# Cross attention and a gated feed-forward layer on one core: finer weight flags in the first tile, and tile 1's attention inputs issued by ScalarE's queue

## The chip, the cores and the metric

One Trainium2 chip, one core of it. The metric is the device time of one execution in microseconds (us), lower is better. A profile is one execution recorded by the hardware profiler; its span runs from the first to the last instruction, so its times and the time of a run differ a little.

## What is computed

For each of 8 batch rows of 256 tokens with 256 channels: layer norm, cross attention with a causal and a padding mask, residual; then layer norm, a gated layer of 1024 units, two hidden layers of 1024 with Gelu, a projection back to 256, residual. All weights of the feed-forward part are ternary with one scale for each output.

```python
    x = x + xattn(layernorm(x), ctx, ctx, mask)      # softmax(q k^T * 256**-0.5, causal, padded) v
    h = layernorm(x)
    h = silu(h @ w1.T * w1_s) * (h @ w2.T * w2_s)     # 256 -> 1024
    h = gelu(h @ h1.T * h1_s)                         # 1024 -> 1024
    h = gelu(h @ h2.T * h2_s)                         # 1024 -> 1024
    x = x + h @ w3.T * w3_s                           # 1024 -> 256
```

## The kernel before

**Tiles.** Two batch rows make a tile of 512 tokens (`TOK`); there are four tiles, 0 to 3. A tile goes through four stages on TensorE: gate and up (`gate_and_up`, line 945), first hidden layer and second hidden layer (`hidden`, line 971, eight output chunks of 128 units each, sixteen matmuls per chunk), and the projection (`down`, line 990). Activations are split in a high and a low part, so each product is two matmuls. While tile t is in its hidden layers, the attention of tile t+1 is computed between the chunks: `scores` in front of the second hidden layer, `turn_probs` behind three of its chunks, `attend` behind five, `turn_rows` in front of `down`.

**Weights.** The weights are 22 pieces of 128 x 1024 floats (512 KB): 0 to 3 gate and up, 4 to 11 the first hidden layer, 12 to 19 the second, 20 and 21 the projection. A chunk of a hidden layer uses one piece. SyncE first copies a piece inside memory (`stage`), and after that copy has landed loads it (`load_piece`). Pieces 0 to 5 are also loaded directly (`load_raw`) for the first tile. SyncE's queue holds all of this in one order, `for at, n in enumerate(order)`, with the stage of a later piece issued behind each load, and between them the loads for tile 1: `load_queries`, `load_query_cols` (the queries transposed, 512 KB), `load_keys` (context columns, two of 256 KB), `load_mask` (256 KB in the core), `load_values` (context rows, 512 KB).

**Flags.** Whether a piece can be multiplied in the fast one-pass float32r form is found out at run time: ScalarE sums the low halves of its words (`test_piece`, line 420, into `low_sums`), one test behind the other. A flag covers a range of pieces: TensorE adds their sums over the partitions (`sum_flag`, line 1009, a matmul with ones), VectorE reduces the result to one number (`take_flag`, line 736), and TensorE reads it and branches between two copies of the product code (`segment`). `FLAG_ENDS` says where the ranges end. HID2A covers pieces 12 to 16, LAST covers all. `sum_flag(HID2A)` stands in front of the eighth chunk of the first hidden layer.

**ScalarE in tile 0.** Behind each Gelu `(layer, chunk)` stand the piece tests of the table `after`. Behind Gelu (0, 2) stands `store_means`, which writes the scaled row means of tile 1 (2 KB) to memory by ScalarE's own DMA queue, and behind Gelu (0, 3) `spread_means`:

```python
            def spread_means(t):
                act.wait_ge(mean_stored, 16 * t)
                act.dma_start(work[:, 0:TOK], means_d[t].rearrange("p r -> (p r)").partition_broadcast(P)
                              ).then_inc(mean_loaded, 16)
```

VectorE's `centre` (line 597) subtracts these means from the transposed queries behind the split of chunk (0, 6); it waits for the transposed queries and for the spread. `scores(1)` wait for `centre`.

Of the kernel before, what the change touches and what calls it, by code (L numbers as in the profile page):

```python
# [18 lines left out]
I32 = mybir.dt.int32  # L19
# [5 lines left out]
P = 128  # L25
BATCH, SEQ, EMB, HID = 8, 256, 256, 1024
PAIR = 2
TOK = PAIR * SEQ
TILES = BATCH // PAIR
ROWS = TOK // P  # L30
EC = EMB // P
HC = HID // P
KEYS = P + SEQ
# [7 lines left out]
GU_P = 2 * EC * HID // PIECE  # L41
H_P = HC * HID // PIECE
DOWN_P = HC * EMB // PIECE
PIECES = GU_P + 2 * H_P + DOWN_P
# [3 lines left out]
HID2_CHUNKS = ((0, 3), (3, 5), (5, 8))  # L48


GATE_UP_A, GATE_UP_B, HID1A, HID1B, HID1C, HID2A, LAST = range(7)
FLAG_ENDS = (2, 4, 7, 9, 12, 17, PIECES)
FLAG_PIECES = (*zip((0, *FLAG_ENDS), FLAG_ENDS[:-1]), (0, PIECES))
RAW = 6
RING = 6
# [3 lines left out]
def xattn_ffn(nc, x, x_cols_d, ctx_rows_d, ctx_cols_d, mask_d, weights_d, scales_d, down_scale_d, out):  # L59
# [5 lines left out]
    with stack:  # L65
# [15 lines left out]
        ctx_rows = sb("ctx_rows", [P, ROWS, EMB])  # L81
# [149 lines left out]
        @block.sync  # L231
        def _(sp):
            def load_queries(t):

                for b in range(PAIR):
                    rows = slice(2 * b, 2 * b + 2)
                    sp.dma_start(x_in[:, rows], x[t, b]).then_inc(x_loaded[b], 16)

            def load_keys(t):
                for b in range(PAIR):  # L240
                    sp.dma_start(ctx_cols[:, b], ctx_cols_d[t, b]).then_inc(ctx_cols_in[b], 16)

            def load_mask(t):
                sp.dma_start(mask[:, :, P:KEYS].bitcast(I32), mask_d[t].partition_broadcast(P)).then_inc(mask_loaded, 16)

            def load_values(t):
                sp.dma_start(ctx_rows[:], ctx_rows_d[t]).then_inc(ctx_rows_in, 16)

            def load_query_cols(t):

                sp.dma_start(q_cols[:], x_cols_d[t].rearrange("b p c t -> p b c t")).then_inc(x_cols_in, 16)

            def load_next(t):

                sp.wait_ge(x_attn_done, ROWS * t)
                load_queries(t)
                load_keys(t)
                load_mask(t)
                load_values(t)
                load_query_cols(t)  # L260

            def stage(n):
                sp.dma_start(staged_d[n], weights_d[n]).then_inc(staged[n], 16)

            def load_piece(n):
                sp.wait_ge(staged[n], 16)
                sp.dma_start(weights[:, n].bitcast(F32), staged_d[n]).then_inc(loaded[n], 16)  # L267

            def store(t):
                for r in range(ROWS):  # L270
                    sp.wait_ge(result_done, ROWS * t + r + 1)
                    sp.dma_start(out_v[t][:, r], residual[:, r]).then_inc(out_stored, 16)

            def load_raw(n):
                sp.dma_start(raw_pieces[n], weights_d[n]).then_inc(raw_in[n], 16)

            load_queries(0)
            load_keys(0)
            sp.wait_ge(x_loaded[0], 16)
            load_values(0)  # L280
            load_raw(0)
            load_raw(1)
            stage(RAW)
            sp.dma_start(scales[:], scales_d).then_inc(scales_in, 16)
            sp.wait_ge(first_scores[3], 1)
            load_raw(2)
            stage(RAW + 1)
            sp.wait_ge(first_probs_turned[3], 1)
            load_raw(3)
            sp.wait_ge(first_attended[3], 1)  # L290
            load_raw(4)
            load_raw(5)
            order = (*range(RAW, PIECES), *range(RAW))

            for at, n in enumerate(order):
                if n == 0:
                    sp.wait_ge(hid_mm, RAW - GU_P)
                load_piece(n)
                if at + 2 < PIECES:
                    stage(order[at + 2])  # L300
                if n == FLAG_PIECES[HID1A][1]:
                    sp.dma_start(down_scale[:], down_scale_d.partition_broadcast(P)).then_inc(down_scale_in, 16)
                    sp.wait_ge(x_attn_done, ROWS)
                    load_queries(1)
                if n == FLAG_PIECES[HID2A][0] + 1:
                    sp.wait_ge(hid_mm, RAW - GU_P)
                    load_query_cols(1)
                    load_keys(1)
                    load_mask(1)
                if n == FLAG_PIECES[HID2A][1]:  # L310
                    load_values(1)
            for t in range(TILES - 2):
                load_next(t + 2)
                store(t)
            for t in range(TILES - 2, TILES):
                store(t)
            sp.wait_ge(out_stored, 16 * ROWS * TILES)
# [95 lines left out]
        def _(act):  # L413
            def test_piece(n):

                act.wait_ge(raw_in[n] if n < RAW else loaded[n], 16)
                if n:
                    act.wait_ge(low_summed, n)
                low = (raw_pieces[n] if n < RAW else weights[:, n]).bitcast(U16)[:, 0:2 * PIECE:2]
                nc.scalar.activation(test_out, low, ACT.Copy, accum_out=low_sums[:, n:n + 1]  # L420
                                     ).then_inc(low_summed, 1)

            def store_means(t):

                act.wait_ge(mean_made, t)
                act.dma_start(means_d[t], mean_scaled[:]).then_inc(mean_stored, 16)
# [90 lines left out]
            def tile(t, tests=None, more=True):  # L517
                tests = tests or {}
                first_layer(t, tests.get("first layer", []))
                for layer in range(2):  # L520
                    for c in range(HC):
                        gelu(t, layer, c)
                        if (layer, c) == (0, 1):
                            set_residual(t)
                        for n in tests.get((layer, c), []):
                            test_piece(n)
                        if more and (layer, c) == (0, 2):
                            store_means(t + 1)
                        if more and (layer, c) == (0, 3):
                            spread_means(t + 1)  # L530
                        if more and (layer, c) == (0, HC - 1):
                            exponentials(t + 1)
                if more:
                    split_xn(t + 1)
                    load_table(1, ACT.Silu)

            def load_table(n, function):
# [28 lines left out]


            tests = {"first layer": list(range(*FLAG_PIECES[HID1A]))}
            after = ((0, 0), (0, 0), (0, 1), (0, 1), (0, 2), (0, 3), (0, 4), (0, 4), (0, 5), (0, 5), (0, 6), (0, 7),
                     (1, 0), (1, 1), (1, 2))  # L570
            for n, at in zip(range(FLAG_PIECES[HID1B][0], PIECES), after, strict=True):
                tests.setdefault(at, []).append(n)
            tile(0, tests)
# [6 lines left out]
        def _(dve):  # L580
# [200 lines left out]
            def tile(t, more=True):  # L781
                first_layer(t)
                for layer in range(2):
                    for c in range(HC):
                        at = (layer, c) if more else None
                        for flag, before in ((HID1B, (0, 2)), (HID1C, (0, 4)), (HID2A, (0, 7)), (LAST, (1, 4))):
                            if t == 0 and at == before:
                                take_flag(flag)
                        if at == (0, 1):
# [90 lines left out]
        def _(pe):  # L880
# [115 lines left out]
            def segment(flag, products):  # L996

                pe.wait_ge(flag_ready, flag + 1)
                value = pe.value_load(seg_flags[0:1, flag:flag + 1].bitcast(I32), min_val=0, max_val=2**31 - 1)
                with pe.If(value == 0):  # L1000
                    products(F32R)
                with pe.Else():
                    products(F32)

            def sum_flag(flag):

                first, end = FLAG_PIECES[flag]
                pe.wait_ge(low_summed, end)
                nc.tensor.matmul(flag_bank(flag), ones[:], low_sums[:, first:end], start=True, stop=True
                                 ).then_inc(flag_mm, 1)  # L1010

            def first_tile():
# [37 lines left out]
                hid1(HID1C, 7)  # L1050
                pe.wait_ge(flag_ready, HID2A + 1)
                scores(1)
                hid2(HID2A, 0, 1, 2)
                for b in range(PAIR):
                    turn_probs(1, b)
                hid2(HID2A, 3)
                pe.wait_ge(probs_evac[1], 1)
                sum_flag(LAST)
                hid2(HID2A, 4)
                pe.wait_ge(flag_ready, LAST + 1)  # L1060
                for b in range(PAIR):
                    attend(1, b)
                segment(LAST, all_tested)

            def all_tested(dt):

                hidden(0, 1, (5, 6, 7), dt)
                turn_rows(1)
                down(0, dt)
                for t in range(1, TILES - 1):  # L1070
                    tile(t, dt)
                tile(TILES - 1, dt, more=False)
# [147 lines left out]
```

## Time and profile before

| | |
|---|---|
| time, median of 3 runs | 373.06 us (372.48 to 374.2) |
| the profiled execution | 373.91 us |
| its span | 372.1 us |
| mean granted clock of TensorE | 0.991 |
| TensorE (PE) busy | 362.0 us, 97% |
| VectorE (DVE) busy | 178.4 us, 48% |
| ScalarE (ACT) busy | 146.9 us, 39% |
| GpSimd (POOL) busy | 33.9 us, 9% |

How to read it: PE are TensorE's matmuls, PEld its weight loads, SP is SyncE, SPq and ACTq are DMA issues in SyncE's and ScalarE's queues. L971 is line 971 of the kernel before. Times count from the start of the span. Busy matmuls overlap each other in the timeline, so the step from one start to the next is what a matmul costs. q1 is the queue on which SyncE's DMAs run, q10 that of ScalarE's.

### The profile page before, as it was taken

To read this page: it belongs to the slowest core of one execution; us is meant where nothing else is said; L and a number is where in the kernel's file an instruction comes from. 1 tells how busy PE (TensorE), PEld (TensorE's weight loads), DVE (VectorE), ACT (ScalarE), POOL (GpSimd) and SP (SyncE) were. 2 spreads that over 40 slices of the span, in tenths; PEclk is the share of its full clock that TensorE was granted. 3 is DMA by queue.
4 is the path that set the end of the run, shared out by engine and by line. 5 is a ranking of instruction groups with operands and counts; after the bars stand their busy time and mean duration, and the time that the engine had idled before them with its cause. 6 is when DMAs were issued, how large, how long until landed. Compare 5 with 4: busy or idle time off the path is not lost.

```text
span 372.1 us, 4712 instructions
## 1 busy us (share of the span) xinstructions
PE 362.0 (97%) x1782; PEld 305.7 (82%) x1782; DVE 178.4 (48%) x403; ACT 146.9 (39%) x247; POOL 33.9 (9%) x59
## 2 busy tenths in 40 slices
PE   8899995999999999999999999999999999999996
PEld 7688884888898888888889888888889888888886
DVE  4857432343665753434555763263455663232334
ACT  5798844473143642162032643134113563112120
POOL 7540103000100004000010005000010000000000
PEclk9999998799999999999999999999999999999999
DMA  7898899999641000000161000000000000000001
GB/s 243 287 351 345 286 339 352 339 350 321 199 145 56 4 0 28 2 0 0 30 227 58 1 0 17 13 0 2 0 0 31 28 3 0 0 0 2 0 2 60
DMA packets 12739, 38.33 MB, mean 103 GB/s; under 512 B 2115, under 2 KB 5061, under 8 KB 12357
## 3 DMA queue, kind: packets, MB, share of 16 engines
q1 hardware_dynamic: 11840, 37.12, 28.3%
q10 hardware_dynamic: 868, 0.80, 0.7%
q8 instruction: 21, 0.34, 0.4%
q14 instruction: 10, 0.07, 0.1%
HBM read 35.80 MB, written 13.64 MB: 133 GB/s over the span
## 4 chain that ended last, share of the span: by engine, by line
PE 85%; DMA 12%; DVE 1%; issue 1%; SPq 1%; POOL 0%; ACT 0%; DVEq 0%; POOLq 0%
PE ring L971 56%; PE ring L945 12%; DMA weights_staged<-in_weights 11%; PE ring L990 8%; PE att L898 2%; PE att L917 2%; DMA weights<-weights_staged 1%; PE ring L1096 1%; PE att L888 1%; PE att L906 1%; SPq L267 0%; PE att L1123 0%; PE ring L1123 0%; PE ring L1105 0%; DVE x_attn L711 0%
## 5 line engine op out<-in xcount | busy, mean ns | idle before, releaser
L971 PE MATMUL ring<-h_hi,weights 128*128 128x512 f32 x512 | 202.4, 395 | 0.4 <-ACT act L514 0.2
L971 PE MATMUL ring<-h_lo,weights 128*128 128x512 f32 x512 | 200.6, 392 | 0.0
L971 PEld LDWEIGHTS ring<-h_hi,weights 128*128 128x128 f32 x512 | 97.0, 189 | 20.6 <-ACT act L514 0.3
L971 PEld LDWEIGHTS ring<-h_lo,weights 128*128 128x128 f32 x512 | 96.9, 189 | 20.1
L514 ACT ACTIVATE act<-ring,scales 128x512 f32<-128x512 f32 x64 | 44.1, 689 | 158.0 <-PE ring L971 158.0
L762 DVE CAST h_hi<-act 128x512 fp32r<-128x512 f32 x64 | 27.7, 433 | 150.4 <-ACT act L514 139.9
L654 DVE TENSOR_TENSOR h_lo<-act,h_hi 128x512 fp32r<-128x512 f32 x96 | 66.2, 689 | 2.6
L945 PE MATMUL ring<-xn_hi,weights 128*128 128x512 f32 (+1 forms) x140 | 51.6, 375 | 0.2 <-DVE xn_lo L730 0.2
L945 PE MATMUL ring<-xn_lo,weights 128*128 128x512 f32 (+1 forms) x140 | 51.1, 371 | 0.0
L502 ACT ACTIVATE gate<-ring,scales 128x512 f32<-128x512 f32 x32 | 22.1, 690 | 33.9 <-PE ring L945 33.9
L751 DVE SCALAR_TENSOR_TENSOR act<-ring,scales,gate 128x512 f32<-128x512 f32 x32 | 24.0, 750 | 17.2 <-PE ring L945 15.6
L990 PE MATMUL ring<-weights,h_hi 128*128 128x256 f32 x128 | 31.1, 285 | 0.0
L990 PE MATMUL ring<-weights,h_lo 128*128 128x256 f32 x128 | 30.9, 283 | 0.0
L945 PEld LDWEIGHTS ring<-xn_hi,weights 128*128 128x128 f32 x140 | 26.3, 188 | 5.3 <-POOL weights L390 0.6
L945 PEld LDWEIGHTS ring<-xn_lo,weights 128*128 128x128 f32 x140 | 26.4, 188 | 4.4
L990 PEld LDWEIGHTS ring<-weights,h_lo 128*128 128x128 f32 x128 | 24.6, 192 | 0.0
L990 PEld LDWEIGHTS ring<-weights,h_hi 128*128 128x128 f32 x128 | 24.6, 192 | 0.0
L492 ACT ACTIVATE h_hi<-act 128x512 fp32r<-128x512 f32 x32 | 20.1, 627 | 1.9 <-DVE act L751 1.9
L420 ACT ACTIVATE scaled<-weights 128x1024 bf16<-128x1024 uint16 x16 | 16.8, 1052 | 6.8 <-DMA weights<-weights_staged 6.6
L356 POOL TENSOR_SCALAR var_eps<-mean_var 128x4 f32<-128x4 f32 (+2 forms) x12 | 2.4, 201 | 133.2 <-DVE mean_var L589 130.7
L775 DVE TENSOR_TENSOR scaled<-ring,down_scale 128x256 f32<-128x256 f32 x16 | 6.8, 423 | 12.0 <-PE ring L990 12.0
L357 POOL TENSOR_TENSOR rstd<-var_eps,minus_half 128x4 f32<-128x4 f32 (+2 forms) x12 | 9.8, 815 | 1.0
(128 smaller groups left out, 215.6 us busy)
## 6 DMA issues: line engine op xcount, KB each, us to landing
weights_staged<-in_weights SPq DMA_DIRECT2D x22, 512.0 KB, 6.8
weights<-weights_staged SPq DMA_DIRECT2D x22, 512.0 KB, 5.4
x_in<-in_x SPq DMA_DIRECT2D x8, 256.0 KB, 2.9
ctx_cols<-in_ctx_cols SPq DMA_DIRECT2D x8, 256.0 KB, 5.4
ctx_rows<-in_ctx_rows SPq DMA_DIRECT2D x4, 512.0 KB, 6.8
out_dram<-residual SPq DMA_DIRECT2D x16, 128.0 KB, 1.7
turned<-in_x_cols SPq DMA_DIRECT2D x3, 512.0 KB, 8.3
mask<-in_mask SPq DMA_DIRECT2D x3, 256.0 KB
```

The lines of the kernel that those rows point to most:

```text
L357: return nc.gpsimd.tensor_tensor(rstd[:, cols], var_eps[:, cols], minus_half[:, cols], op=ALU.pow)
L420: nc.scalar.activation(test_out, low, ACT.Copy, accum_out=low_sums[:, n:n + 1]).then_inc(low_summed, 1)
L492: nc.scalar.activation(h_hi[0][:, c], act32[:, c % 3], ACT.Copy).then_inc(hi_done, 1)
L502: nc.scalar.activation(gate[:, c % 2], ring[2 * c % RING][:], ACT.Silu, scale=gate_scale[:, c:c + 1]).then_inc(gate_done, 1)
L514: nc.scalar.activation(act32[:, n % 3], ring[(2 * HC + HC * layer + c) % RING][:], ACT.Gelu, scale=scale[:, c:c + 1]).then_inc(gelu_done, 1)
L654: nc.vector.tensor_tensor(h_lo[buf][:, c], act32[:, n % 3], h_hi[buf][:, c].bitcast(F32), op=ALU.subtract).then_inc(split, 1)
L751: nc.vector.scalar_tensor_tensor(out=act32[:, c % 3], in0=ring[(2 * c + 1) % RING][:], scalar=up_scale[:, c:c + 1], in1=gate[:, c % 2], op ...
L762: nc.vector.tensor_copy(h_hi[buf][:, c], act32[:, n % 3]).then_inc(hi_made, 1)
L898: ins = nc.tensor.matmul(att[b][:, cols], q_cols[:, b, c, q * P:(q + 1) * P], ctx_cols[:, b, c, 0:(q + 1) * P], start=(c == 0), stop=(c == ...
L945: ins = nc.tensor.matmul(bank[:, toks], w, part[:, k, toks].bitcast(dt), start=(k == 0 and part is xn_hi), stop=(k == EC - 1 and part is x ...
L971: ins = nc.tensor.matmul(bank[:], w, part[:, k].bitcast(dt), start=(k == 0 and part is h_hi[src]), stop=(k == HC - 1 and part is h_lo[src]))
L990: ins = nc.tensor.matmul(bank[:, 0:EMB], part[:, k, r * P:(r + 1) * P].bitcast(dt), w, start=(k == 0 and part is h_hi[0]), stop=(k == last ...
```

## The change

There are nine flags instead of seven. HID2A ends with piece 13, HID2B covers 14 to 16, HID2C 17 to 19, and LAST covers all. TensorE sums and reads them between the chunks of the second hidden layer, and the last three chunks run in a segment of HID2C, not of LAST. The tests are placed one to three Gelus later from piece 14 on. SyncE stages three pieces ahead, not two; down_scale is loaded behind the last piece in place of behind piece 7. The transposed queries, the context columns, the mask and the values of tile 1 leave SyncE's order, with a wait for two hidden chunks that stood in front of them, and are issued by ScalarE behind the Gelu and the tests of (0, 1).

```diff
-GATE_UP_A, GATE_UP_B, HID1A, HID1B, HID1C, HID2A, LAST = range(7)
-FLAG_ENDS = (2, 4, 7, 9, 12, 17, PIECES)
+GATE_UP_A, GATE_UP_B, HID1A, HID1B, HID1C, HID2A, HID2B, HID2C, LAST = range(9)
+FLAG_ENDS = (2, 4, 7, 9, 12, 14, 17, 20, PIECES)
...
+            stage(RAW + 2)
             sp.wait_ge(first_attended[3], 1)
...
+            ahead = 3
...
-                if at + 2 < PIECES:
-                    stage(order[at + 2])
+                if at + ahead < PIECES:
+                    stage(order[at + ahead])
                 if n == FLAG_PIECES[HID1A][1]:
-                    sp.dma_start(down_scale[:], down_scale_d.partition_broadcast(P)).then_inc(down_scale_in, 16)
                     sp.wait_ge(x_attn_done, ROWS)
                     load_queries(1)
-                if n == FLAG_PIECES[HID2A][0] + 1:
-                    sp.wait_ge(hid_mm, RAW - GU_P)
-                    load_query_cols(1)
-                    load_keys(1)
-                    load_mask(1)
-                if n == FLAG_PIECES[HID2A][1]:
-                    load_values(1)
+                if n == PIECES - 1:
+                    sp.dma_start(down_scale[:], down_scale_d.partition_broadcast(P)).then_inc(down_scale_in, 16)
...
+            def load_attention_inputs(t):
+
+                act.dma_start(q_cols[:], x_cols_d[t].rearrange("b p c t -> p b c t")).then_inc(x_cols_in, 16)
+                for b in range(PAIR):
+                    act.dma_start(ctx_cols[:, b], ctx_cols_d[t, b]).then_inc(ctx_cols_in[b], 16)
+                act.dma_start(mask[:, :, P:KEYS].bitcast(I32), mask_d[t].partition_broadcast(P)).then_inc(mask_loaded, 16)
+                act.dma_start(ctx_rows[:], ctx_rows_d[t]).then_inc(ctx_rows_in, 16)
...
                         for n in tests.get((layer, c), []):
                             test_piece(n)
+                        if t == 0 and (layer, c) == (0, 1):
+                            load_attention_inputs(1)
                         if more and (layer, c) == (0, 2):
                             store_means(t + 1)
...
-            after = ((0, 0), (0, 0), (0, 1), (0, 1), (0, 2), (0, 3), (0, 4), (0, 4), (0, 5), (0, 5), (0, 6), (0, 7),
-                     (1, 0), (1, 1), (1, 2))
+            after = ((0, 0), (0, 0), (0, 1), (0, 1), (0, 2), (0, 3), (0, 4), (0, 6), (0, 7), (0, 7), (1, 0), (1, 1),
+                     (1, 2), (1, 3), (1, 4))
...
-                        for flag, before in ((HID1B, (0, 2)), (HID1C, (0, 4)), (HID2A, (0, 7)), (LAST, (1, 4))):
+                        for flag, before in ((HID1B, (0, 2)), (HID1C, (0, 4)), (HID2A, (0, 7)), (HID2B, (1, 1)),
+                                             (HID2C, (1, 4)), (LAST, (1, 7))):
...
-                hid2(HID2A, 0, 1, 2)
+                hid2(HID2A, 0)
+                pe.wait_ge(maxed, ROWS)
+                sum_flag(HID2B)
+                hid2(HID2A, 1)
+                hid2(HID2B, 2)
                 for b in range(PAIR):
                     turn_probs(1, b)
-                hid2(HID2A, 3)
+                hid2(HID2B, 3)
                 pe.wait_ge(probs_evac[1], 1)
-                sum_flag(LAST)
-                hid2(HID2A, 4)
-                pe.wait_ge(flag_ready, LAST + 1)
+                sum_flag(HID2C)
+                hid2(HID2B, 4)
+                pe.wait_ge(flag_ready, HID2C + 1)
                 for b in range(PAIR):
                     attend(1, b)
+                hid2(HID2C, 5, 6)
+                pe.wait_ge(x_attn_done, 2 * ROWS)
+                sum_flag(LAST)
+                hid2(HID2C, 7)
                 segment(LAST, all_tested)
 
             def all_tested(dt):
 
-                hidden(0, 1, (5, 6, 7), dt)
                 turn_rows(1)
```

## Rows read from the trace of the kernel before

**Rows 1.** The page's busy time by engine: us, share of the span, instructions.
```profile
PE 362.0 (97%) x1782; PEld 305.7 (82%) x1782; DVE 178.4 (48%) x403; ACT 146.9 (39%) x247; POOL 33.9 (9%) x59
```
**Rows 2.** The chain that ended last: start us, us, what.
```profile
58.58 4.26 DMA weights<-weights_staged
...
64.06 0.59 PE att L1009 x2
...
64.83 6.02 PE ring L971 x16
...
73.47 10.92 PE ring L971 x48
...
88.70 0.14 PE att L1009 x2
88.84 3.73 PE ring L971 x16
```
**Rows 3.** TensorE's waits from 55 to 75 us: total, times, longest.
```profile
PE att L1009 <- ACT scaled L420: 4.2, 1, 4.2
```
**Rows 4.** TensorE's timeline around two flag sums: start us, us, engine, line, what.
```profile
48.60 0.28 PE L1009 MATMUL att<-low_sums,ones 128*128 128x3 f32 x2
...
59.50 0.39 PE L971 MATMUL ring<-h_lo,weights 128*128 128x512 f32 x1
```
**Rows 5.** Windows of 1 us: engines' busy time, granted clock (PEclk), DMA share, GB/s.
```profile
62.00:63.00 1.00, 0.00 (x0) 0.00 (x0) 0.00 (x0) 0.14 (x1) 0.00 (x0) 0.76 0.33 74
...
69.00:70.00 1.00, 1.00 (x5) 0.77 (x4) 0.00 (x0) 0.00 (x0) 0.00 (x0) 0.83 1.28 524
```
**Rows 6.** ScalarE's timeline, 43 to 64 us; line 514 is the Gelu, 420 a piece's test.
```profile
43.72 1.06 ACT L420 ACTIVATE scaled<-weights 128x1024 bf16<-128x1024 uint16 x1
...
45.29 0.36 ACTq L426 DMA_DIRECT2D means<-mean_scaled  x1
...
52.17 0.33 ACTq L431 DMA_DIRECT2D work<-means  x1
52.67 0.69 ACT L514 ACTIVATE act<-ring,scales 128x512 f32<-128x512 f32 x1 [2.14 <-PE ring L971]
53.26 1.05 ACT L420 ACTIVATE scaled<-weights 128x1024 bf16<-128x1024 uint16 x1
54.21 0.19 ACT L420 ACTIVATION_READ_ACCUMULATOR scaled<-weights 128x1 f32 x1
...
63.92 0.67 ACT L514 ACTIVATE act<-ring,scales 128x512 f32<-128x512 f32 x1
```
**Rows 7.** VectorE's timeline: centring, HID2A's flag, a chunk's last subtraction, normalising.
```profile
65.69 2.25 DVE L597 SCALAR_TENSOR_TENSOR turned<-turned,work 128x256 f32<-128x256 f32 x4
67.84 0.14 DVE L736 TENSOR_REDUCE seg_flags<-att 1x1 f32<-1x5 f32 x1
...
80.35 0.69 DVE L654 TENSOR_TENSOR h_lo<-act,h_hi 128x512 fp32r<-128x512 f32 x1
...
104.29 1.38 DVE L604 TENSOR_SCALAR work<-x_attn,mean_var,rstd 128x256 f32<-128x256 f32 x4
```
**Rows 8.** SyncE's queue: the issue of tile 1's two context columns.
```profile
44.65 2.14 SPq L241 DMA_DIRECT2D ctx_cols<-in_ctx_cols  x2
```
**Rows 9.** Line 426, the store of the means, over three tiles: time to landing.
```profile
DMA to landing us min/median/max: 1.4/2.6/6.9
```
**Rows 10.** DMA from 185 to 195 us: packets, MB, share; an issue, KB, landing.
```profile
q1 hardware_dynamic: 1262, 2.36, 70.3%
...
turned<-in_x_cols SPq DMA_DIRECT2D x1, 512.0 KB, 8.3
```
**Rows 11.** DMA queues from 56 to 58 us: packets, MB, share of 16 engines.
```profile
q1 hardware_dynamic: 110, 0.77, 91.5%
q10 hardware_dynamic: 88, 0.17, 22.4%
```
**Rows 12.** Line 431, the spread of the means, over three tiles: time to landing.
```profile
DMA to landing us min/median/max: 3.0/3.0/8.0
```

## The prediction

> **What bounds the kernel now.** I read four views in this order: the busy shares, the chain that ended last, TensorE's waits, then the timelines of each engine and queue around the one wait found. TensorE is busy for 97% of the span [rows 1], and the chain from 64 us to the end is TensorE work without a gap: four matmul stages per tile, one behind the other [rows 2]. So only what stops TensorE, or adds to its work, can move the time. In the stretch around the first tile it stops once for long: 4.2 us at the flag sum of line 1009, released by ScalarE's test of a weight piece [rows 3]. That piece is 16: its load lands at 62.84 us [rows 2], while TensorE had issued the last matmul of the seventh hidden chunk at 59.50 [rows 4]. HID2A covers pieces 12 to 16, so the eighth chunk of the first hidden layer, queued behind that sum, waits for a piece that the second layer uses two chunks later.
>
> The stop costs twice. The granted clock falls to half inside 62 to 63 us, some 2.6 us after TensorE ran out of work, and comes back inside 69 to 70 us, about 4.5 us after work resumed [rows 5]. The eighth chunk's sixteen matmuls take 6.02 us where three later chunks take 10.92, or 3.64 each [rows 2]: another 2.4 us. Without the stop, scores(1) could start at 59.73 (59.50 and one matmul's issue step of 0.23) + 0.14 for a sum at full clock [rows 2] + 3.64 = 63.5 instead of 70.85 (64.83 + 6.02). That is the prize, up to 7.3 us.
>
> **The change part by part.** *The finer flag.* HID2A now ends with piece 13. Its test is the one ScalarE starts at 53.26 [rows 6], early enough for 59.73. What ends last next is VectorE: it centres the queries behind the seventh Gelu, and takes the flag. Before, that Gelu started at 63.92 [rows 6], the centring at 65.69 and the flag at 67.84, ready by 67.98 [rows 7]: 4.1 us behind the Gelu. With that Gelu at 59.9 the flag is ready at 64.0 and scores(1) start at 64.1. So the flag alone gives 70.85 - 64.1 = 6.75 us, if the centring's inputs are there.
>
> *The move to ScalarE's queue.* Five transfers (queries by columns, two of context columns, mask, values) leave SyncE's queue. SyncE saves nothing on the path: it waits for staged pieces between its loads anyway. The lookahead of three stages and the late down_scale help that stream; no test but piece 16's held TensorE, so I cost both at nothing.
>
> ScalarE issues the five when the second test behind the second Gelu is dispatched, at 43.72 [rows 6]. An issue takes 0.33 to 0.36 us there [rows 6], or 1.07 as SyncE's two context columns did [rows 8]: 1.7 to 5.4 us in all. Behind them on ScalarE stand the third Gelu and piece 11's test. HID1C's sum, which TensorE reaches at 48.60 [rows 4], needs that test, which ends 1.7 us behind the Gelu's start (as from 52.67 to 54.40 [rows 6]). It could be 2.2 us late at the worst (43.72 + 5.4 + 1.7); at the short issue time it is in time. I take nothing, since the next wait swallows it.
>
> The price is in what follows in the same queue. store_means writes 2 KB of row means to memory and spread_means, one Gelu on, waits for that store to land before it reads them back to all partitions. That wait stands on ScalarE ahead of the fifth Gelu and of piece 13's test. Before, the queue held nothing else: issued at 45.29, the spread followed at 52.17, which is the store's 6.9 us landing [rows 6, 9], and the fifth Gelu began at 52.67 when TensorE gave it work. The harm was nil. Now the store stands behind five transfers of 1.8 MB. Call the time at which it lands T.
>
> T by packets: in the third tile's loading the same five and the two query transfers were 1262 packets, 2.36 MB [rows 10]. The queries, 0.52 MB and 144 packets each in the form of the spread (the page's 868 packets on ScalarE's queue are three stores, three spreads and a few), are 288; so 974 remain. Beside SyncE's weight stream, ScalarE's queue got 88 packets through in 2 us while SyncE's got 110 [rows 11]: 44 per us. 974 packets take 22.1 us, to 65.9; the store's own 144 take 3.3 more, to 69.2. Where SyncE's queue runs dry it goes faster. I take T = 67.
>
> The Trainium skill (DMA: Bandwidth & Descriptors, Queues, rings and completion order) says that a ring is consumed in order and that an engine takes turns between the rings that have work. This speaks against the change: by it the means land last. With exact turns ScalarE's queue would get half of the 198 packets, 99 in 2 us, and T would be 43.7 + 19.7 + 2.9 = 66.3; by the row it is 69.2.
>
> Bounds of T: below, the transfers meet no competition. The last of the set landed 8.3 us after its issue [rows 10]; issued at 45.2 it lands at 53.5, and the store, 1.4 to 2.6 us on a quiet queue [rows 9], at 55 to 56. Above, the store lands as much later than its packets as it did before beyond its quiet time, 4.3 us: 69.2 + 4.3 = 73.5.
>
> From T to scores(1) there are two ways. Through the test: fifth Gelu and piece 13's test end 1.8 us after T (52.67 to 54.40 and the dispatch [rows 6]), the sum and the switch take 0.8 (64.06 to 64.83 [rows 2]), the eighth chunk runs at half clock as before, 6.02: T + 8.7. Through the means: the spread is issued at T and lands 8.0 us later beside the weight stream [rows 12]; the centring takes 2.25 (65.69 to about 67.94) [rows 7]: T + 10.3. The second ends last. With T = 67 scores(1) start at 77.4 instead of 70.85: 6.5 us lost, where 6.75 were to be had.
>
> *More segments.* The second hidden layer has eight segments where it had four, and two more flag sums: 4 x 0.09 (a chunk behind a switch takes 3.73, not 3.64) + 2 x 0.14 = 0.64 us [rows 2]. HID2B's flag is taken behind the split of the first chunk. Before, that split's last subtraction started at 80.35 and took 0.69 [rows 7]; with 0.14 for the flag it is ready at 81.2, 7.7 us after scores(1) ended at 73.47, and TensorE, two chunks and a sum on, asks for it after 7.5. So it waits at least 0.2 us; the trace shows no switch that had to follow its flag at once, the nearest had 1.7 us in hand, so at most 1.9. I take 0.4. LAST's flag comes behind the normalising at 104.29 [rows 7] and has some 0.3 us in hand: 0 to 1.4, I take 0.2. Together 1.3 us, on the path in any case.
>
> **Sum.** 6.5 + 1.3 = 7.8 us later. The profiled execution took 373.91 us, 0.85 above the median of the runs shown; 373.06 + 7.8 = 380.9, I say 381. T from 61 to 73 gives scores(1) at 71.4 to 83.4, so 1.9 to 13.9 us lost: 375 to 387.
>
> **The rivals.** 1. *The transfers drain fast* (other side: faster). The place is the store's landing on ScalarE's queue. At T = 55 to 56 the spread lands at 63 to 64, centring ends at 65.3 to 66.3, scores(1) start then: 4.5 to 5.5 us gained, less 1.3: 369 to 370. If the spread too takes only its quiet 3.0 us [rows 12], 367.6. For it: 1.8 MB are small beside the stream's. Against it: the store took 6.9 us to land with nothing ahead of it. It decides at T of about 57: above that TensorE idles over 2.6 us before scores(1), the clock falls, and the 2.4 us are lost again.
> 2. *It comes out even.* T from 57 to 60: the stop moves from the sum to the scores, with the same fall of the clock: scores(1) count as at 69.7 to 72.7, plus 1.3: 373 to 376.
> 3. *The clock falls twice*, once at the sum and once more in the 1.6 us between the end of the eighth chunk and scores(1): 2.4 more, 383.4, inside the range.
> 4. *The SyncE stream, sharing with ScalarE's, is late for HID2B.* Pieces 15 and 16 are tested behind the eighth Gelu; at T = 67 that is near 76, and piece 16 landed at 62.84 before. A delay of over 13 us would be needed.
>
> **How the numbers follow.** The forecast with rival 3 holds 0.74 (375 to 387), rival 1 0.15 (367 to 370.5), rival 2 0.10, rival 4 0.01. Half a per cent, 1.9 us, is about what a measurement of this kernel can tell from no change: under 371.2 is faster, over 374.9 slower. Rival 2 gives most of its chance to no change. So faster 0.15, same 0.08, slower 0.77. The range for 8 in 10 leaves out rival 1 and the top of the forecast: 373 to 386.
>
> **What would show it.** ScalarE's queue with some 1840 packets, and the store of means landing 20 us or more after its issue; the spread issued near 67, not 52.17; TensorE's wait at line 1009's HID2A sum of about 9 us released by ScalarE's test of piece 13; then a second wait at the scores, released by VectorE's centring, which itself waits for the spread; half clock in the eighth chunk. Behind it TensorE without a gap but some tenths at HID2B. If the spread goes out before 57, the forecast is wrong and rival 1 right. If ScalarE is not held by the store, I have misread the order of its queue.

## The result, and the profile after

The changed kernel took 387.24 us (median of 4 runs, 386.44 to 387.71) against 373.63 us for the kernel before beside it: ratio 1.0354, 95% interval 1.0313 to 1.0395. It is slower, as forecast, and 1.2 us above the stated range. Its profiled execution took 387.71 us, with a span of 385.7. A ratio, here and below, is taken from the fast runs alone, so it can differ from the quotient of the medians.

In the changed kernel line 978 is `hidden`, 1016 the flag sum, 905 `scores`, 518 the Gelu, 416 a piece's test, 430 the store of the means, 435 their spread, 603 the centring and 742 the taking of a flag. The chain that ended last, start us, us and what, beside [rows 2]:

```profile
47.83 22.88 DMA means<-mean_scaled
70.73 8.83 DMA work<-means
79.76 0.45 issue
80.21 1.67 DVE turned L603 x3
81.99 2.90 PE att L905 x16
...
93.29 3.90 PE ring L978 x16
97.19 0.66 PE att L913 x6
97.85 3.68 PE ring L978 x16
```

Where the chain of before ran through the load of a weight piece, it now runs for 32 us through the row means of tile 1, 2 KB: 22.9 us until their store lands, 8.8 us for the spread, then the centring, then scores(1), at 81.99 in place of 70.85. The store alone took 6.9 us before [rows 9]. ScalarE's timeline, beside [rows 6] (start us, us, what, idle time before):

```profile
44.37 0.41 ACTq L421 DMA_DIRECT2D turned<-in_x_cols  x1
44.82 0.49 ACTq L423 DMA_DIRECT2D ctx_cols<-in_ctx_cols  x1
...
45.33 0.50 ACTq L423 DMA_DIRECT2D ctx_cols<-in_ctx_cols  x1
45.86 1.21 ACTq L424 DMA_DIRECT2D mask<-in_mask  x1
47.10 0.49 ACTq L425 DMA_DIRECT2D ctx_rows<-in_ctx_rows  x1
...
47.83 0.34 ACTq L430 DMA_DIRECT2D means<-mean_scaled  x1
...
70.73 0.35 ACTq L435 DMA_DIRECT2D work<-means  x1
71.19 0.69 ACT L518 ACTIVATE act<-ring,scales 128x512 f32<-128x512 f32 x1 [20.04 <-DMA means<-mean_scaled]
71.77 1.05 ACT L416 ACTIVATE scaled<-weights 128x1024 bf16<-128x1024 uint16 x1
```

The five issues and their gaps take 3.2 us (44.37 to 47.59). Then ScalarE stands idle for 20 us in front of the fifth Gelu, and piece 13's test starts at 71.77 where it started at 53.26. TensorE's waits from 40 to 130 us, beside [rows 3]:

```profile
PE att L1016 <- ACT scaled L416: 11.5, 1, 11.5
PE att L905 <- DVE seg_flags L742: 2.7, 1, 2.7
PE ring L978 <- DVE seg_flags L742: 0.9, 1, 0.9
```

The first is HID2A's sum, which asks for piece 13; the second is scores(1), released by the flag that VectorE takes behind the centring; the third is HID2B. The granted clock, seventh figure of a window (PEclk), beside [rows 5]:

```profile
63.00:64.00 1.00, 0.00 (x0) 0.00 (x0) 0.00 (x0) 0.00 (x0) 0.00 (x0) 0.76 0.70 283
64.00:66.00 2.00, 0.00 (x0) 0.00 (x0) 0.00 (x0) 0.00 (x0) 1.94 (x1) 0.50 1.13 465
77.00:78.00 1.00, 1.00 (x6) 0.83 (x4) 0.00 (x0) 0.00 (x0) 0.00 (x0) 0.91 1.21 485
79.00:82.00 3.00, 0.32 (x3) 0.01 (x1) 2.26 (x5) 2.57 (x4) 0.00 (x0) 1.00 0.86 321
```

It is half from about 63.5 until the eighth chunk has run for some 3 us, and full again before scores(1). The queues from 50 to 60 us, packets, MB and share, beside [rows 11]:

```profile
q1 hardware_dynamic: 522, 3.13, 74.9%
q10 hardware_dynamic: 620, 1.01, 26.8%
```

### The profile page after: what moved, and what is told of

Read it like the earlier page. It is cut to its first block, busy times and chain, and to the rows that moved or that the text cites. A ratio compares the mean times of both kernels' runs of the same rounds, so it can differ in the third digit from the quotient of the medians.

```text
span 385.7 us, 4744 instructions
## 1 busy us (share of the span) xinstructions
PE 363.9 (94%) x1786; PEld 305.9 (79%) x1786; DVE 177.6 (46%) x405; ACT 146.4 (38%) x247; POOL 33.9 (9%) x59
## 3 DMA queue, kind: packets, MB, share of 16 engines
q10 hardware_dynamic: 1844, 2.63, 2.0%
## 4 chain that ended last, share of the span: by engine, by line
PE 84%; DMA 10%; ACT 2%; DVE 2%; issue 1%; ACTq 1%; DVEq 0%
PE ring L978 53%; PE ring L952 15%; PE ring L997 8%; DMA means<-mean_scaled 6%; DMA work<-means 2%; PE att L905 2%; PE att L924 2%; DMA work<-in_weights 1%; PE ring L1110 1%; PE att L895 1%; ACT scaled L416 1%; PE att L913 1%; DVE turned L603 0%; ACT work L477 0%; DVE h_lo L660 0%
## 5 line engine op out<-in xcount | busy, mean ns | idle before, releaser
L1016 PE MATMUL att<-low_sums,ones 128*128 128x3 f32 (+2 forms) x16 | 2.7, 237 | 11.6 <-ACT scaled L416 11.5
L1016 PEld LDWEIGHTS att<-low_sums,ones 128*128 128x128 f32 x16 | 3.0, 203 | 12.8 <-ACT scaled L416 12.4
```

## The experiments

Each was measured against the kernel before on the same chip; its median there was 372.41 us for the first four and 372.15 us for the last four. The edits move the line numbers, so L983 or L985 of an experiment's kernel is `hidden`, L910 or L912 `scores`, L1021 or L1023 the flag sum, L747 or L749 the taking of a flag.

**1. Inputs back on SyncE, all else changed.**

```diff
+                if n == 13:
+                    sp.wait_ge(hid_mm, RAW - GU_P)
+                    load_query_cols(1)
+                    load_keys(1)
+                    load_mask(1)
+                if n == 17:
+                    load_values(1)
...
-                        if t == 0 and (layer, c) == (0, 1):
-                            load_attention_inputs(1)
```

> The changed kernel with tile 1's transposed queries, context columns, mask and values back in SyncE's queue at the places they had before; flags, tests, lookahead and down_scale stay changed. Theory (the means wait behind the inputs in ScalarE's queue): the store of the means lands near 52 us as before, ScalarE is not held, scores(1) start at 64 to 66 in place of 82.0, the switches and flags cost some 2.4 us as in the changed kernel (13.5 later at the end, 11.1 of it at scores(1)), so about 369 to 371 us, ratio 0.988 to 0.993. Rival 1 (the extra flags and switches on TensorE are what costs): it stays 5 us or more above the kernel before, 379 or up.

370.58 us, ratio 0.9953 (0.9929 to 0.9978), granted clock 1.000. The part of the change without the move is a gain, if a small one (1.8 us); rival 1 falls. TensorE's waits from 40 to 130 us:

```profile
PE ring L983 <- DVE seg_flags L747: 0.9, 1, 0.9
PE att L910 <- DVE seg_flags L747: 0.6, 1, 0.6
```

The 4.2 us stop is gone. scores(1) start at 64.21, which is 6.64 us earlier than before, and HID2B's 0.9 us stays. ScalarE is still held a little, for 3.9 us: the store lands 8.7 us behind its issue, at 53.7, not near 52. From scores(1) to the last scaling the kernel takes 300.64 us (64.21 to 364.85), as the changed one does (81.99 to 382.62), and 298.26 before: 2.4 us of switches and flag waits.

**2. The store of the means ahead of the inputs, on ScalarE.**

```diff
                         if t == 0 and (layer, c) == (0, 1):
+                            store_means(1)
                             load_attention_inputs(1)
-                        if more and (layer, c) == (0, 2):
+                        if more and t > 0 and (layer, c) == (0, 2):
```

> The changed kernel with the store of tile 1's means issued by ScalarE ahead of the five input transfers, the spread where it was. Theory: the store lands near 52, ScalarE is not held for 20 us, TensorE does not stop at HID2A's sum; but the spread still stands behind the inputs in the queue, lands at 72 to 75, and scores(1) start at 74.5 to 77, so 380 to 383 us, 5 us or so under the changed kernel. Rival 2 (the queue is not kept in order, only the load on the DMA engines delays the store): the spread lands near 60 and the time is 369 to 372. Rival 1: no change against the changed kernel, 387.

382.23 us, ratio 1.0277 (1.0211 to 1.0344). The spread went out at 51.24 and took 19.7 us, where the changed kernel's, alone in its queue, took 8.8. Its line's time to landing over the tiles, and VectorE's wait for it:

```profile
DMA to landing us min/median/max: 3.1/3.2/19.7
```

```profile
DVE turned L604 <- DMA work<-means: 5.4, 1, 5.4
```

So the order of the queue is kept: what stands behind the five transfers lands when they are through, whichever of the two small transfers that is. The last of the five landed at 68.4 (21.2 us behind its issue), the spread at 71.0; in the changed kernel it was 67.4 and, for the store, 70.7. ScalarE is no longer held by the store and TensorE does not stop at HID2A's sum; the wait went to scores(1), which start at 73.36. Rival 2 falls.

**3. The inputs behind the spread.**

```diff
                             spread_means(t + 1)
+                        if t == 0 and (layer, c) == (0, 3):
+                            load_attention_inputs(1)
```

> The changed kernel with the five input transfers issued by ScalarE behind the spread of the means (behind Gelu (0, 3)), 7 to 8 us later than in the change. Theory: store at 52, spread at 60 to 61, then the inputs drain at some 44 packets per us beside the weights: queries near 63, columns near 69, mask near 74; scores(1) start at 69 to 70 and the masking waits for GpSimd to 78 or so: 374 to 380 us, clearly under the changed kernel though the inputs start later. Rival 3 (the five transfers slow the weight stream, whatever their order): as slow as the changed kernel, 385 or up.

384.52 us, ratio 1.0307 (1.0224 to 1.039). A miss: I had expected 374 to 380. The means are out of the way, but the inputs now land too late themselves. The transposed queries, issued at 55.23, took 14.8 us, and VectorE then waited for the mask:

```profile
DVE h_hi L768 <- POOL mask L347: 9.5, 1, 9.5
DVE turned L603 <- DMA turned<-in_x_cols: 5.7, 1, 5.7
```

TensorE idles 6.0 us in front of scores(1) and 2.6 us in the first chunk behind them, and the clock falls twice, inside 69 to 70 us and inside 83 to 84 (mean 0.978, the lowest of all runs). I had put the mask's landing at 74; GpSimd began with it at 78.31. By the intervals this kernel is not told from the changed one (1.0313 to 1.0395). Rival 3 has this much for it: beside a lookahead of three the five transfers take over 20 us on ScalarE's queue, and in none of the three orders tried (the change, experiments 2 and 3) were both they and the means in time.

**4. The move alone, on the kernel before.** Old flags and tests, lookahead of two, down_scale early.

```diff
-                if n == FLAG_PIECES[HID2A][0] + 1:
-                    sp.wait_ge(hid_mm, RAW - GU_P)
-                    load_query_cols(1)
-                    load_keys(1)
-                    load_mask(1)
-                if n == FLAG_PIECES[HID2A][1]:
-                    load_values(1)
...
+                        if t == 0 and (layer, c) == (0, 1):
+                            load_attention_inputs(1)
```

> The kernel before with only the five transfers moved to ScalarE's queue: old flags, old tests, lookahead of two, down_scale early. Theory: the store of the means lands near 70, ScalarE is held to there, the tests of pieces 13 to 16 follow it, TensorE stops at HID2A's sum until 76 to 77, scores(1) start at 82 to 85: 384 to 388 us. Rival 1: about the time before, 372 to 375.

380.09 us, ratio 1.0222 (1.0154 to 1.0291). The sign is the theory's, the size is not: the store landed 14.9 us behind its issue, at 63.5, not near 70 (its line's time to landing over the tiles):

```profile
DMA to landing us min/median/max: 1.4/3.0/14.9
```

The move alone costs 7.7 us. Without the move, the rest gains 1.8 (experiment 1). The two make 5.9 of the 13.6 us; something in the change makes the move dearer.

**5. The changed kernel with a lookahead of two.**

```diff
-            stage(RAW + 2)
...
-            ahead = 3
+            ahead = 2
```

> The changed kernel with SyncE staging two pieces ahead, as before, in place of three; all else as changed. Between 50 and 60 us ScalarE's queue got 620 packets through in the changed kernel and 777 in the kernel with the move alone, which has the lookahead of two; the store of the means landed at 70.7 and 63.5. Theory (the deeper lookahead keeps more of SyncE's packets in the rings, and each of ScalarE's packets waits for them): the store lands at 63 to 65, scores(1) start at 74 to 76 in place of 82.0, 379 to 382 us. Rival (the lookahead does not matter; the difference came from the flags or from the moment of issue): the store lands near 70, 386 to 388.

378.9 us, ratio 1.0108 (1.0019 to 1.0197; runs from 376.25 to 382.22, so the size is uncertain by some us). The chain, where L904 is `scores`:

```profile
48.18 14.16 DMA means<-mean_scaled
...
62.36 8.07 DMA work<-means
...
72.84 4.57 PE att L904 x16
```

The store lands at 62.4 in place of 70.7, scores(1) start at 72.84 in place of 81.99, all a little earlier than I had written. The queues from 50 to 60 us:

```profile
q1 hardware_dynamic: 450, 2.59, 67.4%
q10 hardware_dynamic: 749, 1.14, 36.3%
```

One stage more in flight took 129 packets in 10 us from ScalarE's queue and gave SyncE's 0.54 MB. By the medians the kernel stands 6.8 us above the kernel before, by the ratio 4.0 (0.7 to 7.3), where the changed kernel stands 13.6 above. The intervals lie well apart, and the rival (386 to 388) falls: the lookahead is what made the move dearer.

**6. Experiment 1 with a lookahead of two.** The edit of experiment 5 on the kernel of experiment 1.

> The first experiment (inputs on SyncE) with a lookahead of two. It tells whether the lookahead of three earns something of its own when ScalarE's queue is free. Theory: no test but piece 16's held TensorE before, and with the finer flags none does; same as the first experiment within 1.5 us, 370 to 372. Rival (the lookahead is what makes that version faster): back at 373 or above.

370.7 us, ratio 0.9957 (0.993 to 0.9985): the same as experiment 1. With ScalarE's queue free the third stage earns nothing; the gain there is that of the flags, with the tests and the late down_scale that came with them, which were not tried apart. The store of the means, though, lands 5.4 us behind its issue here (6.9 in the kernel before, also with two stages) and 8.7 with three stages in experiment 1, in one profile each: this fits a third stage that delays it even where the inputs are not in its queue.

**7. The means by SyncE, the inputs still on ScalarE.**

```diff
+                if n == 13:
+                    sp.wait_ge(mean_made, 1)
+                    sp.dma_start(means_d[1], mean_scaled[:]).then_inc(mean_stored, 16)
+                if n == 15:
+                    sp.wait_ge(mean_stored, 16)
+                    sp.dma_start(work[:, 0:TOK], means_d[1].rearrange("p r -> (p r)").partition_broadcast(P)
+                                 ).then_inc(mean_loaded, 16)
```

ScalarE's store and spread of tile 1 are left out in exchange.

> The changed kernel, inputs still on ScalarE's queue behind its second Gelu, but the store and the spread of tile 1's means issued by SyncE behind the loads of pieces 13 and 15. Theory (what costs is that the means stand behind the inputs, not the inputs' own transfer): the spread lands near 60 to 62, ScalarE is not held, scores(1) start at 64 to 66: 369 to 373 us. Rival 3 (the inputs themselves come too late beside the weights): scores(1) wait for the columns, 376 or above.

372.94 us, ratio 1.0063 (1.0027 to 1.0099): 0.8 us above the kernel before by the medians, 2.3 by the ratio, where the changed kernel is 13.6 above. TensorE's waits from 40 to 130 us:

```profile
PE ring L985 <- DVE seg_flags L749: 0.9, 1, 0.9
PE ring L985 <- issue: 0.7, 2, 0.5
PE att L912 <- DVE seg_flags L749: 0.6, 1, 0.6
PE att L1023 <- ACT scaled L423: 0.6, 1, 0.6
```

The waits of 11.5 and 2.7 us are gone, and scores(1) start at 66.27. The same 1.8 MB go by the same queue at the same place with the same lookahead; the 2 KB and their spread stand elsewhere. So what costs is that the means stand behind the inputs. The edit does one thing more: SyncE waits for the means to be made and issues nothing from 39.2 to 43.9 us, and the last of the five then lands 16.4 us behind its issue, not 20.3. The inputs are not the cause at the slower pace either: in the changed kernel the transposed queries and both context columns had landed by 60 us, and GpSimd began with the mask at 64.03. Experiment 1 is 1.8 below the kernel before, so 2.6 us by the medians, 4.1 by the ratios, are still lost to the move. Part of that is the issue time: piece 11's test comes late and TensorE waits 0.6 us at HID1C's sum, with 0.5 for the switch behind it.

**8. Experiment 1 with HID2B's and LAST's flags taken earlier.**

```diff
-(HID2B, (1, 1)),
+(HID2B, (1, 0)),
...
-(LAST, (1, 7))
+(LAST, (1, 6))
```

> The first experiment (inputs on SyncE) with VectorE taking HID2B's flag ahead of the split of chunk (1, 0) and LAST's flag ahead of the split of chunk (1, 6), each one split earlier. Theory (TensorE's 0.9 us wait in front of the third chunk of the second hidden layer, and the 0.2 in front of turn_rows, come from VectorE's order): both waits go, 1.0 to 1.4 us under the first experiment, 369 to 370. Rival (TensorE needs that time to read the flag and branch): the waits stay, no change.

369.24 us, ratio 0.9919 (0.9883 to 0.9955), 2.9 us under the kernel before where experiment 1 is 1.8 under, and the fastest of all. The intervals of the two overlap; that the waits are gone is read from the profile. The chain, without a wait from scores(1) on:

```profile
64.13 2.89 PE att L910 x16
67.02 3.67 PE ring L983 x16
70.69 0.12 PE att L1021 x2
70.81 7.41 PE ring L983 x32
78.21 0.65 PE att L918 x6
```

The two chunks around HID2B's switch take 7.41 us in one piece. From scores(1) to the last scaling it is 299.08 us (64.13 to 363.21), 0.8 above the kernel before: so much is left for the four switches, the two sums and scores(1) themselves, which take 2.89 us behind a wait and took 2.62 before without one.

## Why the prediction was right and wrong

**The stop and its prize: right.** Forecast without the move: scores(1) at 64.1. Experiment 1: 64.21, full clock throughout. There the centring still waited 0.3 us for the spread; in experiment 6 it did not, and scores(1) start 4.1 us behind the seventh Gelu (60.87 to 64.96), as forecast.

**The issue on ScalarE: right.** It took 3.2 us, inside 1.7 to 5.4, and the later wait swallowed it. Where that wait is absent it costs one to two microseconds at HID1C's sum and the switch behind it (0.6 and 0.5 in experiment 7, 1.3 and 0.5 in experiment 2).

**The queue of the means: right in mechanism.** ScalarE held at the store (20.0 us), TensorE at HID2A's sum for piece 13, then at scores(1) for the spread: both ways from T were there, in the forecast order. ScalarE's queue had 1844 packets in the profile, where some 1840 were forecast. The Trainium skill (DMA: Bandwidth & Descriptors, Queues, rings and completion order) has it that a ring is consumed in order; experiment 2 shows this, 19.7 against 8.8 us. Whether the engines take exact turns, as the forecast's 66.3 for T assumed, these counts do not show: in packets ScalarE's queue got more than SyncE's, 620 to 522 and 749 to 450, its packets are smaller (620 hold 1.01 MB, SyncE's 522 hold 3.13), and the packets that the profile counts need not be the unit of a turn.

**T: the step that failed.** "The lookahead of three stages and the late down_scale help that stream; no test but piece 16's held TensorE, so I cost both at nothing." I looked at whom the deeper lookahead serves and not at what it does to the other queue. T was 70.7, not 67: 3.7 us. Two errors of opposite sign met in it. The rate of 44 packets per us, read in 2 us of one small transfer, was too low: with the same lookahead of two the store landed at 62.4 and 63.5 (experiments 5 and 4), where the rate gave 69.2 and I took 67. And the third stage, costed at nothing, put 8.4 us on top (62.4 to 70.7). That T came within 4 us is luck: with one of the errors alone it would have been off by 4.6 or by 8.4.

**From T to scores(1): 11.3 us, not 10.3.** The spread took 8.83 us, not 8.0 (8.07 with the lookahead of two, experiment 5), and the rest is the start of the centring (landed 79.56, scores(1) at 81.99).

**More segments: 2.4 us, not 1.3.** HID2B's wait was 0.9 us with some 0.2 more at the restart, where I took 0.4 of a range to 1.9. LAST's flag cost 0.2 us in front of turn_rows and a slower start there. Experiment 8 took out 1.6 of the 2.4 in its profile.

Together 3.7 + 1.0 + 1.1 = 5.8 us, by which the 13.6 us lost (387.24 less 373.63) exceed the 7.8 forecast. The range's top stood at 386 and left the top of the forecast's own range, 387, out.

**The rivals.** The fast drain did not come; even with the means out of the way the move is no gain (experiment 7), so 369 was too good. The second fall of the clock in front of scores(1) did not come in the changed kernel but did in experiment 5; in experiment 3 the clock fell twice too, in front of scores(1) and in the chunk behind them. I had let it fall wherever TensorE idles over 2.6 us; the 2.7 us in front of scores(1) of the changed kernel do not bear that out. Pieces 15 and 16 were tested by 82.31, six us ahead of HID2B's sum at 88.38, so rival 4 did not come.

## What to carry to other kernels

Before moving bulk transfers to another engine's queue, list the small ones already there, and who stands still until they land: with 2 KB behind 1.8 MB the kernel was 13.6 us slower, with the 2 KB taken elsewhere 0.8 by the medians, 2.3 by the ratio. A deeper prefetch is not free just because its own stream neither gains nor loses by it: here it lengthened a wait on the other queue from 14.2 to 22.9 us. And a flag is taken when the engine in between comes to it, so place its reduction by that engine's order of work (1.1 us here by the medians, 1.6 in the profile).

## What the runs showed of the hardware that was not expected

One 512 KB stage more in flight on SyncE's queue moved the landing of a 2 KB store on ScalarE's from 14.2 to 22.9 us behind its issue, at a higher total rate (375 GB/s without it, 416 with it, from 50 to 60 us). Without the five transfers in that queue it landed 5.4 us behind its issue with two stages (experiment 6), 8.7 and 9.2 with three (experiments 1 and 8). That packets of the two queues wait for each other fits the counts, but how an engine chooses was not separated.

The clock did not follow the length of the idle time alone. In the changed kernel TensorE idled 2.7 us in front of scores(1), some 2 us after the clock had come back, and it stayed full. In experiment 5 it idled 2.7 us in front of HID2A's sum, the clock fell some 2 us after that idle time had ended and came back inside 70 to 71 us, TensorE idled 2.0 us in front of scores(1), and the clock was half again within a microsecond of the restart (the seventh figure of a window):

```profile
71.00:72.00 1.00, 0.00 (x0) 0.00 (x0) 1.00 (x3) 1.00 (x2) 0.00 (x0) 1.00 0.59 193
72.00:73.00 1.00, 0.16 (x1) 0.16 (x2) 0.79 (x3) 0.91 (x3) 0.00 (x0) 1.00 0.84 336
73.00:74.00 1.00, 1.00 (x6) 0.91 (x7) 0.00 (x0) 0.98 (x3) 0.00 (x0) 0.80 1.11 373
74.00:75.00 1.00, 1.00 (x4) 0.78 (x3) 0.00 (x0) 1.00 (x1) 0.00 (x0) 0.50 0.79 287
```

scores(1) took 4.57 us there and 2.90 in the changed kernel. Why the two differ stays open.
